# Feature-crossing kernel (DLRM tower): the start of the table look-up re-ordered, the loads of the final layers moved later

## The chip, the cores and the metric

The kernel runs on one core of a Trainium2 chip. The core has engines that run side by side and wait for each other through semaphores: TensorE (PE) multiplies matrices, VectorE (DVE), ScalarE (ACT) and GpSimd (POOL) do elementwise work, SyncE (SP) issues data transfers (DMAs). ACT and POOL issue DMAs too, each on a queue of its own; all queues share 16 DMA engines. The metric is the device time of one execution in microseconds (us), lower is better.

## The reference, cut to what matters

For 512 samples, 32 ids each pick a row of 16 floats from one of 32 tables. The 32 x 16 block of a sample goes through three crossing layers and a small dense network (MLP):

```
x0 = stack([tbl_f[ids[:, f]] for f in range(32)], axis=1)      # 512 x 32 x 16
xk = x0
for W in (W0, W1, W2):                                         # 32 x 32 x 64, 32 x 64 x 64 twice
    xk = relu(einsum('bmd,bhd,mhk->bkd', x0, xk, W))
    outs.append(sum(xk, axis=2))                               # 512 x 64
h = concatenate(outs + [dense_ctx], axis=1)                    # 512 x 208
h = relu(h @ W_top1 + b_top1); h = relu(h @ W_top2 + b_top2)
y = h @ W_top3
```

All is float32.

## The kernel before, in words

**Units.** The samples are worked off in nine units: units 0 and 1 of 32 samples, units 2 to 8 of 64. A unit has 16 columns per sample, so 512 or 1024 columns. A unit goes through these steps: its table rows are gathered (POOL, one indirect DMA per 128 rows, line 415, into `gath`); PE turns the gathered block round (`transpose_x0`, line 858); ACT copies it out of PSUM and writes it to a scratch in HBM (`copy_x0`, lines 547 to 560, tensor `x_scratch` in the profile); SP reads it back in several layouts: `load_rep` (line 324, `x0rep`), `load_own` (line 336, the first 12 of 16 shifted copies, `x0sh_own`, double buffered over the units), `load_far` (line 331, `x0far`), `load_shared` (line 336, the last 4 shifted copies, `x0sh_shared`, one buffer). For a unit of 64 samples these are 0.5 MB, 6 MB, 0.13 MB and 2 MB. The first of these loads waits until all parts of the unit's store have landed (`wait_stored`).

**Layers.** For each layer DVE multiplies the shifted copies with the layer's input, two chunks at a time: layer 0 at line 697 (two products per unit, the first waits for the first two copies, the second for the next two), layer 1 at line 710 (eight products), layer 2 at lines 721 and 726, in place. POOL does four or five chunks of layer 2 (line 448). PE multiplies each product with the weights (line 837) and adds the `x0far` part of layer 0 (line 888, after POOL's product at line 441). ACT moves results (lines 495 and 506). On DVE the order is layer 1 of unit p, layer 0 of unit p+1, layer 2 of unit p. POOL, between its other work, issues 13 gathers per unit of 64 ahead of time, in program order.

**The look-up.** For units 2 to 8 the rows of six small fields (1000 rows each) are not gathered. Their six tables (`tab_sb`) are loaded whole, in two DMAs (line 362), and the ids of these fields are loaded broadcast to 128 partitions in three DMAs of two fields each (line 358, `ids_late`, 448 KB each). Per field j there are five steps: `take_lo(j)` (DVE, line 767, low bits of the ids), `take_run(j)` (DVE, line 775, a one-hot of the run of 16 rows), `find_run(j)` (PE, line 981, one-hot times table), `take_row(j)` (DVE, line 783, picks the row within the run), `find_row(j)` (PE, line 987, adds it into the output). Before, DVE does all six `take_lo` first, and PE turns unit 0 round after `find_row(1)`. The mask of the low bits lies in the PSUM tile `aux`, which `copy_rep(0)` on ACT (line 576) overwrites. PE runs 24 dummy products ahead of the look-up (`keep_busy`, line 844) and 6 behind it. Layer 0 of unit 0 follows on PE.

**The MLP's constants.** Eight DMAs on SP (lines 383 to 391, 1.0 MB together) stand between `load_shared(1)` and the loads of unit 2. PE and ACT wait for them before they begin with unit 3.

Each engine works off its own instructions in the order written; so does SP with its DMAs, including the waits in front of them.

Of the kernel before, what the change touches and what calls it, by code (L numbers as in the profile page):

```python
# [11 lines left out]
P = 128  # L12
M = 32
D = 16
K = 64
# [21 lines left out]
LOOK = len(LOOKED)  # L37
# [38 lines left out]
def build(nc, fold, row_base, dense_t, ids, ids_late, look, table, w0_fwd, w0_bwd, far_mask, w1, w2, w_top1, b_top1, w_top2, b_top2, w_top3, eye, y):  # L76
# [3 lines left out]
    ND = dense_t.shape[0]  # L80
    C1 = H1 // P
    C2 = H2 // P
    NZ = 3
# [3 lines left out]
    with ExitStack() as ctx:  # L87
# [25 lines left out]
        wt1_sb = sb("wt1_sb", [P, 2, H1])  # L113
        fold_sb = sb("fold_sb", [P, K])
# [200 lines left out]
        def _(sp):  # L315
# [39 lines left out]
            sp.dma_start(look_sb, look).then_inc(look_in, 16)  # L355
            for j in range(0, LOOK, 2):
                src = bass.AP(ids_late.tensor, LATE * j, [[0, P], [1, 2 * LATE]])
                sp.dma_start(late_sb[:, LATE * j:LATE * j + 2 * LATE], src).then_inc(late_in[j // 2], 16)
            first = (table.shape[0] - LOOK * LOOK_ROWS) * D
            for at, n in ((0, LOOK_P - LOOK_P % 16), (LOOK_P - LOOK_P % 16, LOOK_P % 16)):  # L360
                src = bass.AP(table.tensor, first + P * at, [[P, n], [LOOK_ROWS * D, LOOK], [1, P]])
                sp.dma_start(tab_sb[at:at + n].rearrange("p (f r) -> p f r", r=P), src).then_inc(tab_in, 16)
            sp.dma_start(mask_sb[:], far_mask).then_inc(w0_in, 16)
            sp.dma_start(w0_sb[:, 0:N0 + 1, :], w0_fwd).then_inc(w0_in, 16)
# [17 lines left out]
            load_shared(1)  # L382
            sp.dma_start(wt1_sb[:, 0, :], w_top1[0:2 * K, :]).then_inc(mlp_in, 16)
            sp.dma_start(wt1_sb[0:K + ND, 1, :], w_top1[2 * K:NZ * K + ND, :]).then_inc(mlp_in, 16)
            sp.dma_start(fold_sb[:], fold).then_inc(mlp_in, 16)
            sp.dma_start(wt2_sb[:], w_top2.rearrange("(c p) n -> p c n", p=P)).then_inc(mlp_in, 16)
            sp.dma_start(wt3_sb[:], w_top3).then_inc(mlp_in, 16)
            sp.dma_start(wt1_sb[K + ND:K + ND + 1, 1, :], b_top1).then_inc(mlp_in, 16)
            sp.dma_start(bt2_sb[:], b_top2).then_inc(mlp_in, 16)
            sp.wait_ge(ones_set, 1)  # L390
            sp.dma_start(mlp_in_2d[K:K + ND, :, :], dense_t.rearrange("n (i b) -> n i b", b=P)).then_inc(mlp_in, 16)
            for p in range(NU - 1):
                if p:
                    load_shared(p + 1)
                if p + 2 < NU:
                    if p == 0:
                        sp.wait_ge(looked_stored, 16)
                    wait_stored(p + 2)
                    load_rep(p + 2)
                    load_own(p + 2, 0)  # L400
                    load_far(p + 2)
                    for g in range(1, NL - 1):
                        load_own(p + 2, g)


# [84 lines left out]
        def _(act):  # L490
# [80 lines left out]
            def copy_rep(p):  # L571
                act.wait_ge(rep_in, 16 * (p + 1))
                if p:
                    act.wait_ge(ring_ready, layer0_turn(p - 1, G0 - 1) + 1)
# [96 lines left out]
        def _(dve):  # L671
# [115 lines left out]
            dve.wait_ge(lo_ready, 1)  # L787
            for j in range(LOOK):
                take_lo(j)
            dve.wait_ge(look_in, 16)  # L790
            take_run(0)
            for j in range(1, LOOK):
                take_run(j)
                take_row(j - 1)
            take_row(LOOK - 1)
# [37 lines left out]
        def _(pe):  # L833
# [161 lines left out]
            find_run(0)  # L995
            for j in range(1, LOOK):
                find_run(j)
                find_row(j - 1)
                if j == 2:
                    transpose_x0(0)  # L1000
            find_row(LOOK - 1)
# [132 lines left out]
```

## Time and profile before

| | us |
|---|---|
| median of 3 runs | 337.85 (337.3 to 339.36) |
| the profiled execution | 338.76 |
| its span in the profile | 337.0 |

| engine | busy us | share of the span |
|---|---|---|
| PE | 313.8 | 93% |
| DVE | 298.6 | 89% |
| POOL | 224.0 | 66% |
| ACT | 94.2 | 28% |

The span is the time from the first to the last recorded instruction; 1.76 us of the execution lie around it. Busy time is that of instructions that compute; waits and DMA issues are not in it. The DMA queue of SP is called q1 in the profile, that of ACT q10, that of POOL q0.

### The profile page before, as it was taken

What the parts mean: (1) busy time and instruction counts of PE and PEld (TensorE: products, weight loads), DVE (VectorE), ACT (ScalarE), POOL (GpSimd) and SP (SyncE); (2) the same over time, 40 slices, a digit from 0 to 9 for tenths busy, and PEclk for the clock granted to TensorE, in tenths of its full rate; (3) what the DMA queues carried; (4) which work ended last, traced back from release to release, by engine and by line L of the source; (5) the groups of instructions that cost most, each with busy time, mean ns of one, the idle gap of its engine ahead of it and who ended that gap; (6) DMA issues with size and microseconds to landing.
All of it is one profiled execution on the core that took longest, in us unless ns stands there. A gap on an engine that the chain in (4) does not pass through costs nothing.

```text
span 337.0 us, 4549 instructions
## 1 busy us (share of the span) xinstructions
PE 313.8 (93%) x1778; PEld 145.9 (43%) x1778; DVE 298.6 (89%) x191; ACT 94.2 (28%) x184; POOL 224.0 (66%) x231
## 2 busy tenths in 40 slices
PE   5795779879989999999999999999999999999997
PEld 5443446327323335343344356533343364443236
DVE  1763969799999999999999999999999999996970
ACT  1000143223038012902082116410550137004212
POOL 4777529779765987798859873988585105920860
PEclk9898599959999999999999999999999999999999
DMA  6539899998598779478927695579635971400000
GB/s 175 109 69 348 265 328 329 365 407 320 184 411 341 262 267 409 165 269 328 416 96 264 237 410 200 200 255 405 252 123 213 424 336 64 187 2 0 0 2 0
DMA packets 24746, 79.49 MB, mean 236 GB/s; under 512 B 11666, under 2 KB 16948, under 8 KB 19477
## 3 DMA queue, kind: packets, MB, share of 16 engines
q1 hardware_dynamic: 13965, 76.74, 60.3%
q10 hardware_dynamic: 7336, 1.58, 2.3%
q0 software_dynamic: 3424, 0.88, 1.8%
q8 instruction: 14, 0.23, 0.3%
q14 instruction: 7, 0.06, 0.0%
HBM read 77.61 MB, written 1.57 MB: 235 GB/s over the span
## 4 chain that ended last, share of the span: by engine, by line
PE 57%; DMA 21%; DVE 8%; issue 6%; SPq 2%; POOL 2%; ACT 2%; ACTq 1%; DVEq 0%; POOLq 0%
PE acc L837 43%; DMA x_scratch<-x_t 6%; DMA x0far<-x_scratch 5%; DMA x0sh_own<-x_scratch 4%; PE x_ps L837 3%; DMA gath<-table,rows_sb 3%; DVE ring L697 3%; PE aux L963 2%; DMA x0sh_own<-ids_late 2%; POOL gath L415 2%; DMA x0rep<-x_scratch 2%; DVE x0sh_shared L726 2%; PE acc L888 1%; DVE x0sh_own L726 1%; ACT x_ps L495 1%
## 5 line engine op out<-in xcount | busy, mean ns | idle before, releaser
L837 PE MATMUL acc<-ring,w_sb 128*64 128x512 f32 (+1 forms) x720 | 150.6, 568 | 13.3 <-DVE ring L697 10.6
L415 POOL DMA_INDIRECT gath<-table,rows_sb x107 | 102.3, 956 | 32.7 <-issue 26.4
L448 POOL TENSOR_TENSOR x0sh_own<-x0sh_own,x_sb 128x1024 f32<-128x1024 f32 (+1 forms) x40 | 85.2, 2166 | 43.5 <-ACT x_sb L495 43.5
L710 DVE TENSOR_TENSOR ring<-x0sh_own,x_ps 128x2048 f32<-128x2048 f32 (+1 forms) x54 | 106.6, 2041 | 0.3 <-ACT x_ps L495 0.3
L837 PEld LDWEIGHTS acc<-ring,w_sb 128*64 128x64 f32 x720 | 60.6, 142 | 94.9 <-issue 69.0
L837 PE MATMUL acc<-x0sh_own,w_sb 128*64 128x512 f32 (+1 forms) x384 | 75.6, 542 | 0.3 <-DVE x0sh_own L726 0.3
L726 DVE TENSOR_TENSOR x0sh_own<-x0sh_own,x_ps 128x2048 f32<-128x2048 f32 (+1 forms) x34 | 63.7, 1933 | 0.0
L495 ACT ACTIVATE x_ps<-acc 64x512 f32<-64x512 f32 (+1 forms) x70 | 36.9, 527 | 76.3 <-PE acc L837 55.9
L837 PEld LDWEIGHTS acc<-x0sh_own,w_sb 128*64 128x64 f32 x384 | 26.8, 137 | 42.6 <-issue 34.1
L697 DVE TENSOR_TENSOR ring<-x0sh_own,aux 128x2048 f32<-128x2048 f32 (+1 forms) x18 | 36.3, 2044 | 9.5 <-DMA x0sh_own<-x_scratch 7.2
L710 DVE TENSOR_TENSOR ring<-x0sh_shared,x_ps 128x2048 f32<-128x2048 f32 (+1 forms) x18 | 36.0, 2040 | 0.0
L424 POOL TENSOR_TENSOR relu_z<-relu_z 128x128 f32<-128x128 f32 (+2 forms) x48 | 26.3, 547 | 6.6 <-ACT relu_z L506 4.6
L837 PE MATMUL acc<-x0sh_shared,w_sb 128*64 128x512 f32 (+1 forms) x128 | 26.8, 540 | 0.0
L506 ACT ACTIVATE relu_z<-acc 128x512 f32<-128x512 f32 (+1 forms) x26 | 14.3, 548 | 40.8 <-PE acc L837 40.2
L726 DVE TENSOR_TENSOR x0sh_shared<-x0sh_shared,x_ps 128x2048 f32<-128x2048 f32 (+1 forms) x11 | 20.6, 1892 | 2.8 <-ACT x_ps L495 2.8
L495 ACT ACTIVATE x_sb<-relu_z 64x512 f32<-64x512 f32 (+1 forms) x36 | 20.9, 581 | 1.3
L721 DVE TENSOR_TENSOR x0sh_shared<-x0sh_shared,x_ps 128x1024 f32<-128x1024 f32 (+1 forms) x16 | 16.8, 1082 | 1.2 <-ACT x_ps L495 1.2
L576 ACT ACTIVATE aux<-x0rep 128x512 f32<-128x512 f32 x16 | 9.0, 593 | 26.3 <-DMA x0rep<-x_scratch 26.2
L441 POOL TENSOR_TENSOR x0far<-x0far 128x128 f32<-128x128 f32 (+1 forms) x8 | 3.6, 444 | 16.3 <-DMA x0far<-x_scratch 10.0
L844 PE MATMUL acc<-ident 128*128 128x128 f32 x66 | 10.1, 317 | 3.6 <-DMA ident<-eye 3.6
L837 PEld LDWEIGHTS acc<-x0sh_shared,w_sb 128*64 128x64 f32 x128 | 9.8, 137 | 7.6 <-issue 5.1
L844 PEld LDWEIGHTS acc<-ident 128*128 128x128 f32 x66 | 9.6, 230 | 4.1 <-DMA ident<-eye 3.6
(66 smaller groups left out, 151.9 us busy)
## 6 DMA issues: line engine op xcount, KB each, us to landing
x0sh_own<-x_scratch SPq DMA_DIRECT2D x14, 2048.0 KB, 16.7
x0sh_own<-x_scratch SPq DMA_DIRECT2D x18, 1024.0 KB, 8.3
x0sh_shared<-x_scratch SPq DMA_DIRECT2D x7, 2048.0 KB, 8.1
x0rep<-x_scratch SPq DMA_DIRECT2D x7, 512.0 KB, 3.7
x0sh_own<-x_scratch SPq DMA_DIRECT2D x4, 512.0 KB, 5.6
x0sh_shared<-x_scratch SPq DMA_DIRECT2D x2, 1024.0 KB, 9.5
gath<-table,rows_sb POOLq DMA_INDIRECT x107, 6.1
x0sh_own<-ids_late SPq DMA_DIRECT2D x3, 448.0 KB, 5.8
```

The lines of the kernel that those rows point to most:

```text
L415: pool.indirect_dma_start(out=gath[p % 2][:, D * jj:D * jj + D], out_offset=None, in_=table, in_offset=bass.IndirectOffsetOnAxis(ap=rows_s ...
L424: nc.gpsimd.tensor_tensor(out, a, b, ALU.add).then_inc(then, 1)
L448: nc.gpsimd.tensor_tensor(chunk, chunk, x2_sb[:, 0:width(p)], ALU.mult).then_inc(p2_pool, 1)
L495: last = nc.scalar.activation(x[64 * half:64 * half + 64, step * t:step * t + n], src[64 * t:64 * t + 64, 0:n], ACT.Relu)
L506: nc.scalar.activation(relu_z[l][:, 0:n], src[:, 0:n], ACT.Relu).then_inc(acc_read, 1)
L576: last = nc.scalar.activation(aux[:, TILE * t:TILE * t + TILE], x0rep[:, TILE * t:TILE * t + TILE], ACT.Copy)
L697: nc.vector.tensor_tensor(ring_slot(p, turn), x0_chunks(p, GC * n, GC), over(aux, p, GC), ALU.mult).then_inc(ring_ready, 1)
L710: nc.vector.tensor_tensor(by_tile(ring_slot(p, turn), p), by_tile(x0_chunks(p, GC * g, GC), p), over_tiles(x1_ps, p, GC), ALU.mult).then_i ...
L721: nc.vector.tensor_tensor(half, half, x2_half, ALU.mult).then_inc(p2_dve, 1)
L726: nc.vector.tensor_tensor(chunk, chunk, over_tiles(x2_ps, p, n), ALU.mult).then_inc(p2_dve, 1)
L837: last = nc.tensor.matmul(to[64 * t:64 * t + 64, 0:n], w, prod[:, n * t:n * t + n], start=start, stop=stop)
L844: nc.tensor.matmul(to[:, 0:P], ident[:], ident[:], start=True, stop=True)
```

## The change

Three places are edited. SP issues the first third of the late ids, then the two table DMAs, then the other two thirds. DVE and PE work the look-up field by field: DVE does `take_lo` of fields 0 and 1, `take_run` of both, and then, for each further field, `take_row` of the field two before, `take_lo` and `take_run`; PE turns unit 0 round after `find_row(2)`; and `copy_rep(0)` on ACT now also waits until all six `take_lo` are done. The eight MLP loads go behind the x0 loads of unit 2.

```diff
-            for j in range(0, LOOK, 2):
+            def load_late(j):
                 src = bass.AP(ids_late.tensor, LATE * j, [[0, P], [1, 2 * LATE]])
                 sp.dma_start(late_sb[:, LATE * j:LATE * j + 2 * LATE], src).then_inc(late_in[j // 2], 16)
+
+            load_late(0)
             first = (table.shape[0] - LOOK * LOOK_ROWS) * D
             for at, n in ((0, LOOK_P - LOOK_P % 16), (LOOK_P - LOOK_P % 16, LOOK_P % 16)):
                 src = bass.AP(table.tensor, first + P * at, [[P, n], [LOOK_ROWS * D, LOOK], [1, P]])
                 sp.dma_start(tab_sb[at:at + n].rearrange("p (f r) -> p f r", r=P), src).then_inc(tab_in, 16)
+            for j in range(2, LOOK, 2):
+                load_late(j)
...
             load_shared(1)
-            sp.dma_start(wt1_sb[:, 0, :], w_top1[0:2 * K, :]).then_inc(mlp_in, 16)
...
-            sp.wait_ge(ones_set, 1)
-            sp.dma_start(mlp_in_2d[K:K + ND, :, :], dense_t.rearrange("n (i b) -> n i b", b=P)).then_inc(mlp_in, 16)
             for p in range(NU - 1):
...
                     for g in range(1, NL - 1):
                         load_own(p + 2, g)
+                    if p == 0:
+                        sp.dma_start(wt1_sb[:, 0, :], w_top1[0:2 * K, :]).then_inc(mlp_in, 16)
...
+                        sp.dma_start(mlp_in_2d[K:K + ND, :, :], dense_t.rearrange("n (i b) -> n i b", b=P)).then_inc(mlp_in, 16)
...
                 act.wait_ge(rep_in, 16 * (p + 1))
-                if p:
+                if p == 0:
+                    act.wait_ge(lo_ready, LOOK + 1)
+                else:
                     act.wait_ge(ring_ready, layer0_turn(p - 1, G0 - 1) + 1)
...
-            for j in range(LOOK):
-                take_lo(j)
+            take_lo(0)
+            take_lo(1)
             dve.wait_ge(look_in, 16)
             take_run(0)
-            for j in range(1, LOOK):
+            take_run(1)
+            for j in range(2, LOOK):
+                take_row(j - 2)
+                take_lo(j)
                 take_run(j)
-                take_row(j - 1)
+            take_row(LOOK - 2)
             take_row(LOOK - 1)
...
             find_run(0)
-            for j in range(1, LOOK):
+            find_run(1)
+            for j in range(2, LOOK):
+                find_row(j - 2)
+                if j == 4:
+                    transpose_x0(0)
                 find_run(j)
-                find_row(j - 1)
-                if j == 2:
-                    transpose_x0(0)
+            find_row(LOOK - 2)
             find_row(LOOK - 1)
```

The changed kernel's lines are numbered some 4 to 10 higher, so line 981 becomes 991, line 987 becomes 997 and line 858 becomes 868.

PE at the start of the program, before: 24 dummy products, then the look-up (981 is `find_run`, 987 `find_row`) and the turning round of unit 0 (858).

```order
L844 MATMUL acc<-ident 128x128 x24
L981 MATMUL x_ps<-x0sh_own 128x448 x2
L987 MATMUL x_ps<-x0sh_own 96x448
L981 MATMUL x_ps<-x0sh_own 128x448
L987 MATMUL x_ps<-x0sh_own 96x448
L858 MATMUL aux<-ident,gath 64x128 x2
```

PE at the same place in the change.

```order
L854 MATMUL acc<-ident 128x128 x24
L991 MATMUL x_ps<-x0sh_own 128x448 x2
L997 MATMUL x_ps<-x0sh_own 96x448
L991 MATMUL x_ps<-x0sh_own 128x448
L997 MATMUL x_ps<-x0sh_own 96x448
L991 MATMUL x_ps<-x0sh_own 128x448
L997 MATMUL x_ps<-x0sh_own 96x448
L868 MATMUL aux<-ident,gath 64x128 x2
```

Seven look-up products now stand ahead of the turning round of unit 0, where five stood.

SP around the loads of unit 2, before (383 to 391 are the MLP loads, 324, 336 and 331 the loads of unit 2, the last row is `load_shared(2)`).

```order
L336 DMA x0sh_shared<-x_scratch 128x1x2048 [waits p2_used]
L383 DMA wt_sb<-w_top 128x512
...
L391 DMA mlp_in_2d<-dense_t 16x512 [waits ones_set]
L324 DMA x0rep<-x_scratch 128x1x1024 [waits rep_copied,x0_stored0,looked_stored]
L336 DMA x0sh_own<-x_scratch 128x1x2048 [waits p2_used]
L336 DMA x0sh_own<-x_scratch 128x1x2048
L331 DMA x0far<-x_scratch 128x2x128 [waits far_used]
L336 DMA x0sh_own<-x_scratch 128x1x4096 [waits p2_used] x2
L336 DMA x0sh_shared<-x_scratch 128x1x4096 [waits p2_used]
```

SP at the same place in the change.

```order
L336 DMA x0sh_shared<-x_scratch 128x1x2048 [waits p2_used]
L324 DMA x0rep<-x_scratch 128x1x1024 [waits rep_copied,x0_stored0,looked_stored]
L336 DMA x0sh_own<-x_scratch 128x1x2048 [waits p2_used]
L336 DMA x0sh_own<-x_scratch 128x1x2048
L331 DMA x0far<-x_scratch 128x2x128 [waits far_used]
L336 DMA x0sh_own<-x_scratch 128x1x4096 [waits p2_used] x2
L400 DMA wt_sb<-w_top 128x512
...
L408 DMA mlp_in_2d<-dense_t 16x512 [waits ones_set]
L336 DMA x0sh_shared<-x_scratch 128x1x4096 [waits p2_used]
```

The eight MLP loads now stand ahead of `load_shared(2)` instead of ahead of the loads of unit 2.

## Rows read from the trace of the kernel before

**Rows 1.** Busy time by stretch; columns: stretch, length, engines, TensorE clock, DMA, GB/s

```profile
80.00:100.00 20.00, 19.13 (x114) 7.91 (x112) 20.00 (x10) 2.76 (x7) 14.94 (x23) 1.00 0.85 308
```

**Rows 2.** The chain of waits: start, duration, what it was

```profile
15.06 1.52 PE x_ps L987 x2
...
17.97 0.75 PE x_ps L987 x2
18.72 0.39 PE aux L858 x4
...
19.87 2.33 DMA x_scratch<-x_t
...
57.97 6.55 DMA x0rep<-x_scratch
...
82.70 6.29 DMA x_scratch<-x_t
```

**Rows 3.** PE in order of time: start, duration; in brackets the idle time before

```profile
3.60 7.46 PE L844 MATMUL acc<-ident 128*128 128x128 f32 x48 [3.60 <-DMA ident<-eye]
13.01 2.05 PE L981 MATMUL x_ps<-x0sh_own 125*128 125x448 f32 x4 [1.95 <-DVE x0sh_own L775]
```

**Rows 4.** DVE in order of time, the look-up

```profile
7.89 2.21 DVE L767 TENSOR_TENSOR x0sh_own<-x0sh_own,aux 128x448 int32<-128x448 int32 x4 [4.12 <-DMA x0sh_own<-ids_late]
...
14.04 0.68 DVE L783 SCALAR_TENSOR_TENSOR x0sh_own<-x0sh_own,x_ps 128x448 f32<-128x448 int32 x1 [0.58 <-PE x_ps L981]
```

**Rows 5.** DVE in order of time, layer 0 of units 2 and 3

```profile
67.37 2.29 DVE L697 TENSOR_TENSOR ring<-x0sh_own,aux 128x2048 f32<-128x2048 f32 x1 [2.32 <-issue]
70.30 2.29 DVE L697 TENSOR_TENSOR ring<-x0sh_own,aux 128x2048 f32<-128x2048 f32 x1 [0.65 <-DMA x0sh_own<-x_scratch]
...
97.29 4.47 DVE L697 TENSOR_TENSOR ring<-x0sh_own,aux 128x2048 f32<-128x2048 f32 x2
```

**Rows 6.** The three id loads (line 358), issue to landing; SP's table issues

```profile
DMA to landing us min/median/max: 5.2/5.8/7.5
...
4.04 2.20 SPq L362 DMA_DIRECT2D x0sh_own<-table  x2
```

**Rows 7.** The eighth gather of POOL, and gathers' landing until 30 us

```profile
12.50 1.18 POOL L415 DMA_INDIRECT gath<-table,rows_sb  x1 [0.30 <-issue]
...
DMA to landing us min/median/max: 2.3/2.4/5.6
```

**Rows 8.** Busy time by stretch, as rows 1

```profile
15.00:16.00 1.00, 1.00 (x3) 0.50 (x3) 1.00 (x3) 0.00 (x0) 0.77 (x1) 0.50 0.09 8
58.00:59.00 1.00, 1.00 (x12) 0.65 (x10) 1.00 (x2) 0.38 (x1) 0.70 (x2) 1.00 0.97 309
90.00:91.00 1.00, 1.00 (x8) 0.44 (x6) 1.00 (x2) 0.00 (x0) 0.90 (x3) 1.00 0.73 135
107.00:108.00 1.00, 1.00 (x12) 0.71 (x14) 1.00 (x1) 0.97 (x3) 1.00 (x2) 1.00 0.81 344
```

**Rows 9.** SP's issues for unit 3 in order of time

```profile
89.01 0.51 SPq L324 DMA_DIRECT2D x0rep<-x_scratch  x1
89.57 1.25 SPq L336 DMA_DIRECT2D x0sh_own<-x_scratch  x2
```

**Rows 10.** These two own loads: issue to landing, first 6.0, second 8.3

```profile
DMA to landing us min/median/max: 6.0/7.1/8.3
```

**Rows 11.** DMA queues, 84 to 85 us: packets, MB, share of 16 engines

```profile
q1 hardware_dynamic: 24, 0.39, 99.5%
```

**Rows 12.** DMA queues, 86 to 87 us

```profile
q10 hardware_dynamic: 609, 0.15, 66.2%
```

**Rows 13.** POOL, and PE at line 858, in order of time

```profile
98.82 0.46 POOL L441 TENSOR_TENSOR x0far<-x0far 128x128 f32<-128x128 f32 x1 [1.33 <-DMA x0far<-x_scratch]
...
106.96 0.66 PE L858 MATMUL aux<-ident,gath 128*64 128x128 f32 x8 [0.61 <-DMA gath<-table,rows_sb]
...
141.07 0.66 PE L858 MATMUL aux<-ident,gath 128*64 128x128 f32 x8 [0.56 <-DMA gath<-table,rows_sb]
```

More of the change, by code:

```diff
@@ L382, in _ @@
             load_shared(1)
-            sp.dma_start(wt1_sb[:, 0, :], w_top1[0:2 * K, :]).then_inc(mlp_in, 16)
[L384 to L389, printed above, removed]
-            sp.wait_ge(ones_set, 1)
-            sp.dma_start(mlp_in_2d[K:K + ND, :, :], dense_t.rearrange("n (i b) -> n i b", b=P)).then_inc(mlp_in, 16)
             for p in range(NU - 1):
@@ L403, in _ @@
                         load_own(p + 2, g)
+                    if p == 0:
+                        sp.dma_start(wt1_sb[:, 0, :], w_top1[0:2 * K, :]).then_inc(mlp_in, 16)
+                        sp.dma_start(wt1_sb[0:K + ND, 1, :], w_top1[2 * K:NZ * K + ND, :]).then_inc(mlp_in, 16)
+                        sp.dma_start(fold_sb[:], fold).then_inc(mlp_in, 16)
+                        sp.dma_start(wt2_sb[:], w_top2.rearrange("(c p) n -> p c n", p=P)).then_inc(mlp_in, 16)
+                        sp.dma_start(wt3_sb[:], w_top3).then_inc(mlp_in, 16)
+                        sp.dma_start(wt1_sb[K + ND:K + ND + 1, 1, :], b_top1).then_inc(mlp_in, 16)
+                        sp.dma_start(bt2_sb[:], b_top2).then_inc(mlp_in, 16)
+                        sp.wait_ge(ones_set, 1)
+                        sp.dma_start(mlp_in_2d[K:K + ND, :, :], dense_t.rearrange("n (i b) -> n i b", b=P)).then_inc(mlp_in, 16)
         @block.gpsimd
```

## The prediction

> **What bounds the kernel now.** I first looked where the engines stop being idle. From 80 us on DVE is busy all of the time and PE 19.13 of 20 us [rows 1]: from there the two pace the kernel together, and time can be won only by bringing them to that state sooner, or lost by making them wait again. Then I read the chain of waits for what holds them up before [rows 2]. It is a relay. Unit 0 is turned round at 18.72 us, behind look-up products; its store takes 2.33 us; the loads of unit 2 are issued at 57.97 us and `x0rep` takes 6.55 us to land; the store of unit 3 takes 6.29 us after its last issue at 82.70. Last I read PE and DVE in order of time at the start and at layer 0 of units 2 and 3, and the DMA queues around the store of unit 3.
>
> **The look-up: minus 1.5 us at unit 0.** Before, PE's dummy products end at 3.60 + 7.46 = 11.06, then PE waits 1.95 us for the first one-hot until 13.01 [rows 3], because DVE does six `take_lo` first and the last third of the ids, the slowest of the three, takes 7.5 us to land [rows 6]. The first third lands before 7.89 [rows 4]. In the change DVE needs two `take_lo` (2.21/4 = 0.55 each) and two `take_run` (0.6 to 0.68, as the other row has it) after 7.89 [rows 4]: the one-hots are there at 9.6 and 10.2, so `find_run(0)` starts when the dummies end, at 11.06. The tables, then ahead of two thirds of the ids, must have landed by then; before, queued behind all of the ids, they held nothing up at 13.01 [rows 3], and each DMA here took 5.2 to 7.5 us [rows 6], so from an issue at 3.1 to 3.5 they land at 8.3 to 11.0.
>
> From 11.06 the two engines alternate. `take_row(0)` starts 1.03 us after the first product (13.01 to 14.04) [rows 3, 4]: 12.09. DVE then works row 0, lo 2, run 2, row 1, lo 3, run 3, row 2: five at 0.6 and two at 0.55 are 4.1, to 16.2. PE adds 0.15 for the hand-over and 0.75 for `find_row(2)` [rows 2]: unit 0 is turned round at 17.1 to 17.2 against 18.72. DVE paces this, as its three operations per field (1.75 us) are more than PE's two (1.5). The eighth gather of unit 0 is issued at 12.50 and lands 2.3 to 2.4 us later by most rows, 5.6 at the worst [rows 7]: 14.9, at the worst 18.1. The second third of the ids is issued behind the table's two DMAs, whose issue takes SP 2.20 us [rows 6], so from about 5.3; with 5.2 to 7.5 us to land it is there at 10.5 to 12.8, and it is wanted at 12.7: just in time. Taken: **1.5 us**; ends 0 (gathers at their worst) and 1.9 (the whole of PE's wait). The new wait of `copy_rep(0)` for all `take_lo` costs nothing: the last one is done at about 18.5, and `x0rep` of unit 0 is issued only after the store lands, at 22.2 before, 20.7 then. Were that cover gone, ACT would hold up layer 0 of unit 0.
>
> These 1.5 us pass through the relay of units 0 and 1: each store, load and product there waits for the one before. The end of the look-up on DVE (it moves by about 2.7 us) hides behind these loads, so nothing more comes from it.
>
> **The MLP loads: minus 3 us at unit 2.** Before, 1.02 MB of MLP constants sit ahead of the loads of unit 2 on SP's queue, and DVE waits 2.32 and 0.65 us at layer 0 of unit 2 [rows 5]. The issue of the loads itself waits for unit 2's store, which I leave where it is in the relay: 57.97 - 1.5 = 56.5. What loads take behind an empty queue is shown by unit 3: issued from 89.01, first own pair landed 89.57 + 6.0 = 95.6, second 90.2 (the two issues share 1.25 us) + 8.3 = 98.5 [rows 9, 10], so 6.6 and 9.5 us after the first issue. For unit 2 that gives 63.1 and 66.0. DVE is free at 67.37 - 2.32 - 1.5 = 63.55, and again at 65.85: both waits are gone but for 0.15 us. At this point DVE is 1.5 + 2.97 - 0.15 = **4.3 us** ahead of before. SP's eight issues themselves cost nothing: SP idles between the loads of unit 2 and `load_shared(2)`.
>
> **Unit 3: most of it is given back.** The megabyte has not gone, it stands ahead of `load_shared(2)` now. And the store of unit 3 does not get through while SP's queue moves a large load: between 84 and 85 us SP's queue holds 99.5% of the engines and ACT's queue moves nothing [rows 11], though the stores were issued by 82.70 [rows 2]; from 86 to 87 ACT's 609 packets go [rows 12], and the loads of unit 3 begin at 89.01 [rows 9], some 3.5 us after SP's queue ran dry, which I put at 85.5. So the question is when `load_shared(2)` is through. The loads of a unit of 64 take the queue from 90.3 (73% of the slice) to 107.8 [rows 8], 17.5 us; unit 2's are as many bytes and go from 56.5 + 1.25 = 57.75 to 75.25. The MLP's 1.02 MB at 309 GB/s, the rate of the slice in which they moved before [rows 8], take 3.3 us, with small packets at their slowest perhaps 4.4: to 78.6 or 79.7, 79.1 taken. `load_shared(2)`, queued by then, is 2.1 MB; at 0.39 MB per us [rows 11] that is 5.4 us: to 84.5, against 85.5. The stores of unit 3 are ready at about 80 and wait for that. So unit 3's loads begin **1.0 us** earlier (0 to 1.5), not 4.3.
>
> At layer 0 of unit 3 DVE had 1.0 us to spare: its second product began at 97.29 + 4.47/2 = 99.5 [rows 5], the load had landed at 98.5. DVE comes there 4.3 us early, finds the pairs landing at 94.6 and 97.5, and is then 99.5 - 97.5 = **2.0 us** ahead. PE loses a little more: POOL waits 1.33 us for `x0far` of unit 3, and PE then 0.61 us for the gathers that POOL issues behind it [rows 13]. `x0far` comes 1.0 earlier, so PE turns unit 4 round 1.0 earlier; of its next such wait, 0.56 us at unit 5 [rows 13], it gets back all, as POOL has caught up by then: 1.56. DVE at 2.0 and PE at 1.56 pace the rest together.
>
> **Sum.** About 1.7 us: 338.76 - 1.7 = 337.1 for an execution like the profiled one (337.0 of span, 1.76 around it). That execution lies 0.91 above the median of 337.85, so against the median the forecast is **336.1**. One per cent, 3.4 us, is about what a measurement can tell from no change.
>
> **A rule against the rows.** ACT's store waits out a whole large load [rows 11, 12]. The Trainium skill ("DMA: Bandwidth & Descriptors", section "Queues, rings and completion order") says that each DMA engine goes round the queues that have work, finishing a packet of one before it turns to the next. By that rule a store of ACT would get its turn between the small MLP transfers; the rows show no such case. It is the first rival's mechanism: 334.0 by the rule, 336.1 by the rows.
>
> **Rivals.** (1) *The store of unit 3 slips in ahead of `load_shared(2)`*, among the MLP transfers, or these last longer than I think. Then unit 3's loads come in time, DVE keeps 4.3, and PE gets 1.5 + 1.33 + 0.56 = 3.4: with the two together 3.9, **334.0**. For it: the stores are ready at about 80, `load_shared(2)` starts at 79.1 by my sum, and an error of a few us in either decides. Against it: all three stores must make it. 0.30. (2) *The look-up brings nothing*, as the gathers of unit 0 or the later two thirds of ids arrive late: without the 1.5 us, 336.1 + 1.5 = **337.6**. For it: the ids are just in time. 0.12. (3) *Slower*: PE falls to the lower clock in the look-up. Before, after its idle 1.95 us, PE had a granted clock of 0.50, that is 1.2 GHz, at 15 to 16 us [rows 8], and a step took 1.52 us against 0.75 [rows 2]. In the change seven steps stand ahead of unit 0; at 1.52 each from 11.06 they end at 21.7 against 18.72, 3.0 us later, and this goes down the relay in place of the 1.5 gained: 336.1 + 4.5 = **340.6**. It decides if the clock falls before 14 us. Against it: the idle time that preceded the fall is what the change removes. 0.12, and half of that above 1% if the ids are late too. The Trainium skill ("TensorE: Matmul & The Clock Gate", section "What's actually happening") says that the low clock is the default and that activity lifts it; the trace agrees, and by that rule the fall is unlikely here.
>
> **Numbers.** Forecast 0.46, rivals 0.30, 0.12, 0.12. The forecast's own range, with the look-up at 0.9 to 1.9 and the MLP at 3.3 to 4.4 us, is 335.2 to 337.2. The range for 8 in 10 takes in rivals 1 and 2 and some of 3: 333.4 to 338.4. Faster by over 1% needs 334.47 or less: most of rival 1 and a little of the forecast, 0.28. Slower by over 1%: 0.06. Within: 0.66.
>
> **What would show it.** PE's first `find_run` at 11.1 without a wait, unit 0 turned round at 17.2, granted clock 1.00 until then. The loads of unit 2 issued at about 56.5, and no DVE wait over 0.3 us at its layer 0. The loads of unit 3 issued at about 88, and there a new DVE wait of about 2 us and then 0.6 at layer 0 (none in rival 1, with an issue before 86). I am wrong if the look-up is slower than the dummies allow, if unit 2's store comes much sooner without the MLP traffic, or if a unit after 3 gives back more.

## The result: slower by 0.4 to 0.8 per cent, and the profile after

The changed kernel took 340.71 us (median of 11 runs, 339.62 to 342.67) against 337.79 us of the kernel before on the same chip (11 runs, 336.06 to 339.36): a ratio of **1.0076**, 95% interval 1.0046 to 1.0105. On another chip it was 1.0035 (0.9999 to 1.0071). The forecast was 336.1 us, a gain, with 333.4 to 338.4 as the range for 8 in 10; the measured median lies above it. The profiled execution took 341.05 us, with a span of 339.2.

The start, PE in order of time (start, duration, instruction, in brackets the idle time before it and what ended it); it answers [rows 3] and the first rows of [rows 2]:

```profile
3.80 8.40 PE L854 MATMUL acc<-ident 128*128 128x128 f32 x48 [3.80 <-DMA ident<-eye]
12.04 1.67 PE L991 MATMUL x_ps<-x0sh_own 125*128 125x448 f32 x4
...
15.84 0.92 PE L997 MATMUL x_ps<-x0sh_own 128*96 128x448 f32 x2
...
17.68 0.92 PE L997 MATMUL x_ps<-x0sh_own 128*96 128x448 f32 x2
18.52 0.44 PE L868 MATMUL aux<-ident,gath 128*64 128x128 f32 x4
```

PE's wait for the first one-hot is gone, and yet unit 0 is turned round (line 868) at 18.52, where it was at 18.65 by PE's own rows (18.72 in the chain of [rows 2]). The cause stands in DVE's rows of the same stretch, which answer [rows 4]:

```profile
8.91 1.27 DVE L782 SCALAR_TENSOR_TENSOR x0sh_own<-x0sh_own 125x448 f32<-125x448 int32 x2
12.99 0.68 DVE L790 SCALAR_TENSOR_TENSOR x0sh_own<-x0sh_own,x_ps 128x448 f32<-128x448 int32 x1 [2.81 <-PE x_ps L991]
...
14.84 0.68 DVE L790 SCALAR_TENSOR_TENSOR x0sh_own<-x0sh_own,x_ps 128x448 f32<-128x448 int32 x1
...
16.68 0.68 DVE L790 SCALAR_TENSOR_TENSOR x0sh_own<-x0sh_own,x_ps 128x448 f32<-128x448 int32 x1
```

The one-hots are ready at 10.2, and now DVE waits 2.81 us for PE, whose dummy products last until 12.2. From there each field takes 1.85 us (12.99, 14.84, 16.68), the sum of DVE's three operations.

DVE at layer 0 of units 2 and 3 (line 704), to be held against [rows 5]:

```profile
66.35 2.28 DVE L704 TENSOR_TENSOR ring<-x0sh_own,aux 128x2048 f32<-128x2048 f32 x1
68.98 2.29 DVE L704 TENSOR_TENSOR ring<-x0sh_own,aux 128x2048 f32<-128x2048 f32 x1 [0.35 <-DMA x0sh_own<-x_scratch]
97.60 2.29 DVE L704 TENSOR_TENSOR ring<-x0sh_own,aux 128x2048 f32<-128x2048 f32 x1 [1.77 <-DMA x0sh_own<-x_scratch]
100.57 2.29 DVE L704 TENSOR_TENSOR ring<-x0sh_own,aux 128x2048 f32<-128x2048 f32 x1 [0.69 <-DMA x0sh_own<-x_scratch]
132.55 4.47 DVE L704 TENSOR_TENSOR ring<-x0sh_own,aux 128x2048 f32<-128x2048 f32 x2
```

Here the waits moved from unit 2 to unit 3, as forecast. The last row, layer 0 of unit 4, began at 131.46 before: DVE is 1.09 us late there. SP's issues between units 2 and 3 (the duration is how long the issue itself holds SP), which answer [rows 9]:

```profile
62.21 0.59 SPq L400 DMA_DIRECT2D wt_sb<-w_top  x1
...
64.31 6.69 SPq L404 DMA_DIRECT2D wt_sb<-w_top  x1
71.04 3.28 SPq L405 DMA_DIRECT2D wt_sb<-b_top  x1
74.36 1.31 SPq L406 DMA_DIRECT2D bt_sb<-b_top  x1
75.72 1.68 SPq L408 DMA_DIRECT2D mlp_in_2d<-dense_t  x1
77.44 0.52 SPq L336 DMA_DIRECT2D x0sh_shared<-x_scratch  x1
89.72 0.52 SPq L324 DMA_DIRECT2D x0rep<-x_scratch  x1
```

The eight MLP issues hold SP from 62.21 to 77.40, and `load_shared(2)` goes in the very next row. The loads of unit 3 follow 12.28 us later, at 89.72; before, it was 9.99 us (79.02 to 89.01). The DMA queues in between, at 76 to 82, 82 to 83, 84 to 85 and 86 to 87 us (packets, MB, share of 16 engines), against [rows 11, 12]:

```profile
q1 hardware_dynamic: 1237, 1.95, 106.5%
...
q1 hardware_dynamic: 67, 0.36, 93.7%
...
q1 hardware_dynamic: 26, 0.43, 100.1%
...
q1 hardware_dynamic: 23, 0.20, 46.7%
q10 hardware_dynamic: 296, 0.07, 32.5%
```

Until 82 SP's queue (q1) moves 0.33 MB per us, in 1237 packets that are mostly small (the last of unit 2's loads among them), then the shared load at 0.36 to 0.43, and ACT's stores (q10) get their first packets at 86 to 87, although they were issued from 83.33 on. SP's queue runs dry within that microsecond (46.7%); before it did so between 85 and 86. Last, POOL and PE at units 3 to 5, against [rows 13]:

```profile
100.86 0.46 POOL L446 TENSOR_TENSOR x0far<-x0far 128x128 f32<-128x128 f32 x1 [1.94 <-DMA x0far<-x_scratch]
...
109.45 0.66 PE L868 MATMUL aux<-ident,gath 128*64 128x128 f32 x8 [2.01 <-DMA gath<-table,rows_sb]
...
143.36 0.66 PE L868 MATMUL aux<-ident,gath 128*64 128x128 f32 x8 [1.05 <-DMA gath<-table,rows_sb]
```

Unit 4 is turned round 2.49 us later than before, unit 5 2.29. That is the whole loss: from unit 5's turn to the end of the span it is 195.8 us here (339.2 - 143.36) and was 195.9 before (337.0 - 141.07).

### The profile page after: what moved, and what is told of

Its sections match the earlier page's. It is cut to its first block, busy times and chain, and to the rows that moved or that the text cites. A ratio compares the mean times of both kernels' runs of the same rounds, so it can differ in the third digit from the quotient of the medians.

```text
span 339.2 us, 4550 instructions
## 1 busy us (share of the span) xinstructions
PE 313.5 (92%) x1778; PEld 148.7 (44%) x1778; DVE 298.9 (88%) x191; ACT 94.3 (28%) x184; POOL 223.9 (66%) x231
## 4 chain that ended last, share of the span: by engine, by line
PE 53%; DMA 13%; POOL 12%; DVE 8%; issue 8%; ACT 3%; ACTq 1%; SPq 1%; DVEq 0%
PE acc L847 38%; POOL gath L420 7%; DMA x0sh_own<-x_scratch 5%; DMA x_scratch<-x_t 4%; POOL x0sh_own L453 3%; PE x_ps L847 3%; DMA gath<-table,rows_sb 3%; PE acc L854 3%; DVE ring L704 3%; PE aux L973 2%; ACT x_ps L500 2%; DVE x0sh_shared L733 2%; POOL relu_z L429 2%; PE acc L898 1%; DVE x0sh_own L733 1%
## 5 line engine op out<-in xcount | busy, mean ns | idle before, releaser
L847 PE MATMUL acc<-ring,w_sb 128*64 128x512 f32 (+1 forms) x720 | 147.6, 563 | 11.8 <-DVE ring L704 9.5
L847 PEld LDWEIGHTS acc<-ring,w_sb 128*64 128x64 f32 x720 | 61.9, 142 | 88.8 <-issue 64.0
L847 PE MATMUL acc<-x0sh_own,w_sb 128*64 128x512 f32 (+1 forms) x384 | 77.1, 549 | 2.0 <-POOL x0sh_own L453 1.7
L854 PE MATMUL acc<-ident 128*128 128x128 f32 x66 | 11.0, 338 | 3.8 <-DMA ident<-eye 3.8
L854 PEld LDWEIGHTS acc<-ident 128*128 128x128 f32 x66 | 10.5, 250 | 4.3 <-DMA ident<-eye 3.8
```

Source lines behind the costliest of these rows:

```text
L847: last = nc.tensor.matmul(to[64 * t:64 * t + 64, 0:n], w, prod[:, n * t:n * t + n], start=start, stop=stop)
L854: nc.tensor.matmul(to[:, 0:P], ident[:], ident[:], start=True, stop=True)
```

## The experiments

Two theories went into the first four runs. **A, the clock**: behind the earlier look-up PE idles 4.64 us before layer 0 of unit 0 (24.63 to 29.27), the granted clock falls to 0.50 (1.2 GHz; 1.00 is 2.4), and the relay of units 0 and 1 loses by it. **B, the queue**: the MLP megabyte, now ahead of `load_shared(2)`, holds up unit 3 by more than it gives at unit 2. The later runs look into what the first left over, the place of unit 0's transpositions in the look-up. The chips differ a little, so the ratio to the kernel before on the same chip counts:

| run | look-up | MLP loads behind | median us | before | ratio (95%) |
|---|---|---|---|---|---|
| after | new | x0 loads of unit 2 | 340.71 | 337.79 | 1.0076 (1.0046 to 1.0105) |
| e1 | new | `load_shared(1)` (as before) | 339.13 | 338.38 | 1.0000 (0.9963 to 1.0038) |
| e2 | old | unit 2 | 340.08 | 338.38 | 1.0030 (0.9987 to 1.0072) |
| e3 | old | unit 3 | 336.97 | 338.38 | 0.9964 (0.9931 to 0.9998) |
| e4 | new, 22 more dummies | unit 2 | 340.16 | 338.38 | 1.0033 (0.9997 to 1.0070) |
| e5 | new | unit 2 | 340.34 | 338.86 | 1.0035 (0.9999 to 1.0071) |
| e6 | new, early turn | unit 2 | 339.02 | 338.86 | 1.0007 (0.9972 to 1.0042) |
| e7 | new | unit 3 | 338.52 | 338.86 | 0.9987 (0.9953 to 1.0021) |
| e8 | new, early turn | unit 3 | 336.57 | 338.86 | 0.9930 (0.9891 to 0.9970) |
| e9 | new, early turn | `load_shared(1)` | 337.23 | 338.03 | 0.9972 (0.9941 to 1.0002) |
| e10 | as e8 | unit 3 | 335.60 | 338.03 | 0.9952 (0.9916 to 0.9989) |
| e11 | as e3 | unit 3 | 337.76 | 338.03 | 0.9996 (0.9964 to 1.0028) |
| e12 | as e8, 14 dummies for 24 | unit 3 | 335.40 | 338.03 | 0.9918 (0.9888 to 0.9948) |

One profiled execution of each gives the steps below (us; that of e11, at 342.42 us the longest of its 13 runs, is left out): PE's first look-up product, unit 0 turned round, SP's issue of `load_rep(2)`, of `load_shared(2)` and of `load_rep(3)`, DVE's layer 0 of unit 4, and the span.

| | first product | turned | rep(2) | shared(2) | rep(3) | layer 0 of unit 4 | span |
|---|---|---|---|---|---|---|---|
| before | 13.01 | 18.65 | 57.97 | 79.02 | 89.01 | 131.46 | 337.0 |
| after | 12.04 | 18.52 | 56.89 | 77.44 | 89.72 | 132.55 | 339.2 |
| e1 | 11.54 | 18.06 | 59.52 | 78.88 | 89.08 | 132.76 | 337.8 |
| e2 | 13.39 | 17.58 | 58.30 | 77.07 | 89.42 | 133.58 | 338.6 |
| e3 | 12.27 | 16.46 | 57.18 | 76.66 | 86.97 | 129.94 | 334.9 |
| e4 | 12.05 | 18.54 | 60.34 | 79.78 | 92.09 | 133.22 | 338.9 |
| e5 | 10.74 | 17.22 | 59.12 | 78.61 | 90.80 | 133.57 | 339.0 |
| e6 | 11.58 | 16.23 | 53.57 | 74.04 | 86.23 | 130.24 | 337.0 |
| e7 | 10.58 | 17.07 | 56.58 | 75.14 | 84.47 | 128.13 | 333.4 |
| e8 | 10.91 | 15.55 | 54.06 | 72.96 | 84.48 | 129.90 | 336.2 |
| e9 | 11.53 | 16.17 | 58.40 | 78.56 | 88.41 | 130.76 | 335.7 |
| e10 | 11.10 | 15.75 | 57.39 | 74.81 | 84.79 | 128.70 | 333.6 |
| e12 | 9.63 | 14.79 | 55.20 | 73.17 | 82.81 | 126.90 | 331.8 |

From layer 0 of unit 4 to the end they need 204.9 to 206.8 us (span less the column before it). The longest, 206.3 to 206.8, are those of after, e6 and e8, in which PE waits 1.05 to 1.40 us for gathers at unit 5's turn. From that turn on every one of them needs 195.8 to 196.2 us. So what the edits do is done by then, and the columns on the left say where.

**e1, the look-up alone.** The changed look-up, the MLP loads left where they were:

```diff
-            for j in range(0, LOOK, 2):
+            load_late(0)
...
+            for j in range(2, LOOK, 2):
+                load_late(j)
```

> The new look-up order alone, the MLP loads where they were before. Theory A (clock): the earlier end of the look-up leaves PE idle for longer (4.6 us against 3.2) ahead of layer 0 of unit 0, the granted clock falls for layer 0 of units 0 and 1, and the relay of stores and loads loses more than the look-up gains: 338.5 to 340, with the loads of unit 1 issued later than 40.3 us. Theory B (queue): all of the loss comes from the MLP loads ahead of load_shared(2), so this kernel is as fast as before or faster, 336 to 337.8.

Measured: 1.0000 of before. PE's rows:

```profile
11.54 1.67 PE L990 MATMUL x_ps<-x0sh_own 125*128 125x448 f32 x4
...
18.06 0.44 PE L867 MATMUL aux<-ident,gath 128*64 128x128 f32 x4
```

The first product needs no wait, but 6.52 us lie between it and the turn, as 6.48 in the changed kernel. Alone the look-up neither gains nor costs anything that this run can tell. Nor does the time decide between the theories: the median, 339.13, lies in A's range and above B's, and 0.75 us above that of the kernel before, while the ratio is 1.0000.

**e2, the MLP loads alone.** The old look-up, the MLP loads in the loop:

```diff
-            sp.dma_start(wt1_sb[:, 0, :], w_top1[0:2 * K, :]).then_inc(mlp_in, 16)
...
+                    if p == 0:
+                        sp.dma_start(wt1_sb[:, 0, :], w_top1[0:2 * K, :]).then_inc(mlp_in, 16)
```

> The MLP loads behind the x0 loads of unit 2, the look-up as before. Theory A: about as before, 337 to 338.5; the waits of DVE at layer 0 of unit 2 go and waits of about the same size come at unit 3. Theory B: slower by as much as the whole change or nearly, 339.5 to 341, with the loads of unit 3 issued 1.5 us or more later than 89.0 us.

Measured: 1.0030, its interval just reaching below 1. PE's look-up in the old order, in an execution whose granted clock stayed at 1.00 through it:

```profile
13.39 1.74 PE L982 MATMUL x_ps<-x0sh_own 125*128 125x448 f32 x4 [1.52 <-DVE x0sh_own L776]
...
17.58 0.44 PE L859 MATMUL aux<-ident,gath 128*64 128x128 f32 x4
```

SP's issues and DVE's layer 0 of units 2 and 3:

```profile
62.01 0.63 SPq L396 DMA_DIRECT2D wt_sb<-w_top  x1
...
64.20 6.57 SPq L400 DMA_DIRECT2D wt_sb<-w_top  x1
...
75.31 1.71 SPq L404 DMA_DIRECT2D mlp_in_2d<-dense_t  x1
77.07 0.52 SPq L336 DMA_DIRECT2D x0sh_shared<-x_scratch  x1
89.42 0.52 SPq L324 DMA_DIRECT2D x0rep<-x_scratch  x1
```

```profile
64.82 2.29 DVE L698 TENSOR_TENSOR ring<-x0sh_own,aux 128x2048 f32<-128x2048 f32 x1 [0.24 <-issue]
69.17 2.29 DVE L698 TENSOR_TENSOR ring<-x0sh_own,aux 128x2048 f32<-128x2048 f32 x1 [2.06 <-DMA x0sh_own<-x_scratch]
98.50 2.29 DVE L698 TENSOR_TENSOR ring<-x0sh_own,aux 128x2048 f32<-128x2048 f32 x1 [2.61 <-issue]
101.61 2.29 DVE L698 TENSOR_TENSOR ring<-x0sh_own,aux 128x2048 f32<-128x2048 f32 x1 [0.82 <-DMA x0sh_own<-x_scratch]
```

The same pattern as in the changed kernel: eight issues that hold SP for 15.0 us, `load_shared(2)` in the next row, unit 3's loads 12.35 us behind it, and at unit 3 waits of 2.61 and 0.82 us that the kernel before did not have. At unit 2 waits of 2.3 us in all are left.

**e3 and e11, the MLP loads behind unit 3.** As e2, with one figure changed:

```diff
-                    if p == 0:
+                    if p == 1:
```

> The look-up as before; the MLP loads behind the x0 loads of unit 3, so that nothing stands ahead of load_shared(2) that did not stand there. Both theories: the waits of DVE at layer 0 of unit 2 go (3 us) and none comes at unit 3. Theory B: 334.5 to 336, as the MLP's place is all that counts. Theory A: 335 to 337, as part of it goes to the state of PE's clock at units 1 and 2.

> The look-up of before, MLP loads behind unit 3's x0 loads: 0.9955 to 0.998 of before. If the changed look-up with its transpositions put back is worth its 0.9 us, 0.5 to 1.5 us above the run before this one; if it is worth nothing, within 0.5 us of it.

Measured: 0.9964, and 0.9996 on another chip. In the profile of e3 the loads of unit 3 come 10.31 us behind `load_shared(2)` again, and DVE has no wait there:

```profile
65.92 2.29 DVE L698 TENSOR_TENSOR ring<-x0sh_own,aux 128x2048 f32<-128x2048 f32 x1 [2.39 <-issue]
69.14 2.29 DVE L698 TENSOR_TENSOR ring<-x0sh_own,aux 128x2048 f32<-128x2048 f32 x1 [0.93 <-DMA x0sh_own<-x_scratch]
95.78 4.48 DVE L698 TENSOR_TENSOR ring<-x0sh_own,aux 128x2048 f32<-128x2048 f32 x2
```

But the waits at unit 2, which both theories had expected to go, stand there as before, 2.39 and 0.93, with no MLP packet anywhere near. In this execution they cannot have been the MLP's. e11 missed its 0.9955 to 0.998. It was 2.2 us above e10 beside it by the medians and 1.5 by the ratios, where 0.5 to 1.5 were expected for the look-up; their intervals overlap. In e11's profiled execution the clock fell in the look-up, as it had in that of the kernel before: 0.57 at 15 to 16 us and 0.50 from 16 to 18, behind an idle time of 2.32 us, and 5.63 us from the first product (13.98) to the turn (19.61).

**e4, dummies behind the look-up.** The changed kernel with more dummy products, to keep the clock up:

```diff
-            keep_busy(6, acc[1])
+            keep_busy(20, acc[1])
...
+                if p == 1:
+                    keep_busy(8, bank(1, 0))
```

> The whole change, with 20 in place of 6 dummy products of PE behind the look-up and 8 new ones ahead of layer 0 of unit 1, so that PE does not idle there. Theory A: the granted clock stays at 1.00 through layer 0 of units 0 and 1, the loads of unit 1 are issued before 40.3 us, and the time falls by 2 to 3.5 us, to 337 to 338.5. Theory B: the time stays at 340 to 341.

Measured: 1.0033, as e5. The granted clock (the column before the last two) at 27 to 33 us, in the changed kernel and in e4:

```profile
27.00:33.00 6.00, 3.60 (x16) 1.86 (x18) 2.58 (x3) 0.00 (x0) 4.64 (x5) 0.50 1.01 365
```

```profile
27.00:33.00 6.00, 2.95 (x31) 1.96 (x32) 2.58 (x3) 0.28 (x1) 4.67 (x5) 1.00 0.99 316
```

The dummies brought PE back to the upper level there, and unit 1 was turned round at 33.28 instead of 33.79; yet `load_rep(1)` was still issued at 41.25 (41.09 in the changed kernel). Theory A falls for this stretch: PE was not what unit 1's loads waited for. From 36 to 39 us the clock fell to 0.69 in e4 too.

**e5, the changed kernel again**, as the yardstick of the next three:

> The changed kernel itself, on the chip of the next three, as their yardstick. Both theories: 1.006 to 1.009 of before, that is 2.0 to 3.0 us over it; unit 0's rows turned round near 18.5 us, unit 1's loads of x0rep issued near 41.1 us, the four matrix loads of unit 3's layer 0 with VectorE waits of together 2 to 3.5 us. If it comes out within 0.3% of before, the first comparison's 1.0076 holds an offset of its chip, and the cost of the change is nearer to the 0.3% of the two single parts.

Measured: 1.0035, below the 1.006 to 1.009 expected, with an interval that just reaches 1. Its profile repeats the steps at unit 3: 78.61 to 90.80, 12.19 us. Which of the two ratios of the changed kernel is nearer to the truth stays open; their intervals overlap.

**e6, the turn one field earlier.** The transpositions of unit 0 back behind `find_row(1)`, where they stood before the change:

```diff
-                if j == 4:
+                if j == 3:
                     transpose_x0(0)
```

> The change with one line moved: the transpositions of unit 0's gathered rows stand behind find_row(1), as before the change, and not behind find_row(2). Theory of the place (the new look-up is no shorter, because VectorE needs 1.85 us for each field, and the transpositions wait behind one more field than before): turned round near 16.8 instead of 18.5 us, x0rep of unit 0 issued near 20.4 instead of 22.1, of unit 1 near 39.4 instead of 41.1; 1.0 to 1.7 us below the changed kernel on this chip. Theory of the queue alone (what is lost at units 0 and 1 is taken up again where unit 2 and 3 wait for loads that SP's queue sets): within 0.5 us of the changed kernel, with longer waits of VectorE at layer 0 of unit 2.

Measured: 1.0007, 1.3 us under e5 by the medians and 0.9 by the ratios, with intervals that overlap.

```profile
11.58 1.67 PE L991 MATMUL x_ps<-x0sh_own 125*128 125x448 f32 x4
...
16.23 0.44 PE L868 MATMUL aux<-ident,gath 128*64 128x128 f32 x4
```

4.65 us from first product to turn instead of 6.48, with no wait for the gathers, and `load_rep(1)` issued at 38.04 instead of 40.09. In the rows the theory of the place holds; the time alone could not show it.

**e7, MLP behind unit 3, and e8 and e10, both repairs.** The edits are those of e3 and e6 on the changed kernel.

> The changed look-up as it is, the MLP loads behind the x0 loads of unit 3 instead of unit 2. Theory of the queue: no wait of VectorE at layer 0 of unit 3, the wait for x0far of unit 3 on POOL near 1.5 us, 2.0 to 3.5 us below the changed kernel, 0.996 to 0.999 of before. Theory of the place alone (the loss sits in the look-up): 0 to 1 us below the changed kernel, still 1.004 or more of before.

> Both edits together: the changed look-up with the transpositions behind find_row(1), and the MLP loads behind the x0 loads of unit 3. If both theories hold, the gains add: 3.0 to 5.0 us below the changed kernel, 0.991 to 0.996 of before. If the loads of unit 2 and 3 take the look-up's gain back, it is the time of the run with the MLP loads moved alone, within 0.5 us.

> The kernel with both repairs (transpositions behind find_row(1), MLP loads behind unit 3's x0 loads) once more, on a chip that it shares with the next: 0.991 to 0.996 of before if its first result holds. If its 0.993 was an offset of the chip, 0.997 or more.

Measured: e7 0.9987, 1.8 us under e5 (2.0 to 3.5 were expected); e8 0.9930, 3.8 us under e5; e10 0.9952 on another chip. Together the two repairs give more than either alone (1.3 and 1.8 us alone, 3.8 together). Alone neither is clear of e5's interval; together they are, and with both the kernel beats the one before. e7's profile shows the step at unit 3 without the MLP:

```profile
75.14 0.51 SPq L336 DMA_DIRECT2D x0sh_shared<-x_scratch  x1
84.47 0.51 SPq L324 DMA_DIRECT2D x0rep<-x_scratch  x1
```

9.33 us, and DVE without a wait at layer 0 of unit 3. In the profile of e8 there are waits of 1.01 and 0.54 us, and 11.52 us between the two issues. There the queue isn't last: ACT's last store issue ended at 83.16, only 1.3 us before the loads.

**e9, early turn with the MLP loads at their old place.**

> The changed look-up with the transpositions behind find_row(1), the MLP loads at the place of before. Theory of the place: turned round 4.65 us behind the end of the dummies, so near 16 us, where the changed look-up needs 6.5 us and the look-up of before 4.2 us behind a first field that starts some 1.5 us later; 0.5 to 1.5 us below before, that is 0.996 to 0.9985. If the look-up's place is worth nothing without the MLP loads moved, because the store of unit 2 or 3 waits for SP's queue either way: 0.999 to 1.002. No wait of VectorE at layer 0 of unit 3 by either, loads of unit 3 issued 10 us behind the shared load ahead of them.

Measured: 0.9972, turned round at 16.17, 4.64 us behind the first product, and no wait of DVE at unit 3; as the theory of the place has it, though the interval still touches 1.

**e12, fewer leading dummies**, on top of both repairs:

```diff
-            keep_busy(24, acc[1])
+            keep_busy(14, acc[1])
```

> The kernel with both repairs and 14 leading dummy products instead of 24. Theory that the dummies' end sets the start of the look-up: the dummies end near 9.2, the first field starts when its one-hot is ready, 9.4 to 9.7, instead of 10.6 to 12, and unit 0 is turned round near 14.5, or near 15.5 where its eighth gather, issued at 12.5, has to be waited for; 0.5 to 1.2 us below the kernel with 24. Rival, the tables: they land after 10.5, PE waits for them, and the time stays within 0.4 us. Rival, the clock: with fewer dummies the granted clock falls to 0.50 in the look-up, a field costs PE 3 us instead of 1.85, unit 0 is turned round at 17 or later, 1 us or more slower than with 24.

Measured: 0.9918, the lowest ratio of all. The granted clock stays at 1.00 through the look-up.

```profile
3.72 4.88 PE L854 MATMUL acc<-ident 128*128 128x128 f32 x28 [3.72 <-DMA ident<-eye]
9.63 1.74 PE L991 MATMUL x_ps<-x0sh_own 125*128 125x448 f32 x4 [1.02 <-DMA x0sh_own<-table]
...
14.79 0.44 PE L868 MATMUL aux<-ident,gath 128*64 128x128 f32 x4 [0.38 <-DMA gath<-table,rows_sb]
```

The first product comes at 9.63, so in the kernels with 24 it was the dummies that set it. Behind them the tables are next (1.02 us of wait) and the gathers of unit 0 after that (0.38). The gain in time over e10, 0.34% by the ratios and 0.2 us by the medians, is within the intervals (0.5 to 1.2 us were expected); the 1.0 us at the turn is in the rows.

## Why the prediction was wrong

**The look-up term, minus 1.5 us, came to nothing.** The mechanism went as written: no wait for the one-hot, PE at the upper clock, DVE setting the pace, and the ids and gathers in time. From first product to turn I had about 6.1 us, the rows say 6.5. What failed is what this was held against, at both ends. I took the 18.72 of one execution as the old look-up's time, while my own rows showed that in this execution the clock had dropped to 0.50 at 15 to 16 us and a step took 1.52 us [rows 8, 2]. I used that row for a rival, and not for the baseline. Without the drop the old order goes from its first product to the turn in 4.19 us (e2 13.39 to 17.58, e3 12.27 to 16.46), not 5.64. And I took 11.06 of the same execution as the end of the dummies, where the first product came at 10.58 to 12.05 in the five executions with the new order, at 12.04 in the profile after. So the change starts the look-up earlier, by 1.5 us on the means of the table (12.89 to 11.39), and puts 2.3 us more in front of the turn: one more field on DVE (1.83 us, the turn's place in e6 against e5) and a third DVE operation in the fields ahead of it (0.46). The means of the turn are 17.56 for the old order (3 executions), 17.88 for the new (5), 15.93 with the early turn (4). With e11's execution, in which the clock dropped too, the old order's mean is 18.08; either way the two are within 0.4 us. The drop is therefore not an accident of one execution: of the four with the old order it came in the two in which PE had idled longest before the first product (1.95 and 2.32 us, against 1.52 and 0.95). Rival 2, that the look-up brings nothing, came true, by another mechanism than its late ids or gathers. Rival 3 did not: the clock stayed at 1.00 through the look-up, and that its 340.6 lies next to the measured 340.71 is a coincidence.

**The MLP loads at unit 2, minus 3 us, came only by a chance of order.** In the profile after, the forecast holds: unit 2's loads issued at 56.89 (56.5 said), waits of 0 and 0.35. But in e5, the same kernel, they are issued at 59.12 and DVE waits 2.23 and 0.68 us, and in e3 the waits are there without any MLP traffic. What differs is whether unit 2's store gets through ahead of the 1 MB of `load_shared(1)`, a race of half a microsecond. In the profile after ACT issued its last store of unit 2 at 55.19 and SP `load_shared(1)` at 55.58, and unit 2's loads were issued 1.31 us behind that. In e5 the last store came at 54.27 behind a load issued at 53.52, and they were issued 5.60 us behind it. Of the ten executions of the table with the MLP loads moved, the store won in three (after, e6, e8: 1.28 to 1.59 us, waits of 0 to 0.35 us at unit 2) and lost in seven (5.3 to 7.1 us, waits of 1.40 to 4.61 in all). At the old place the eight issues do cost something when the store wins: in e1 it had no packet left from 56 on, and unit 2's loads were issued at 59.52, right behind the eighth issue. And even the profile after was only 1.3 us ahead at DVE's second product of unit 2 (68.98 against 70.30), not 4.3.

**Unit 3 gave back more than all of it; this is the step that failed on the change's own ground.** I had unit 2's loads on the queue from 57.75 to 75.25, the MLP through at 79.1, `load_shared(2)` at 84.5, and unit 3's loads 1.0 us earlier. SP's queue in the profile after, at 57 to 58, 58 to 59, 76 to 77 and 78 to 79 us:

```profile
q1 hardware_dynamic: 24, 0.20, 93.7%
...
q1 hardware_dynamic: 51, 0.42, 100.9%
...
q1 hardware_dynamic: 25, 0.41, 99.4%
...
q1 hardware_dynamic: 185, 0.30, 89.0%
```

From 57 to 60 us the queue moves 0.98 MB: by its size and its place that is `load_shared(1)`, issued at 55.58, and my sum did not have it ahead of unit 2's loads. These then take 17.5 us, as I had it, but from 60 to about 77.5, where the packets turn small. The MLP takes until 82, some 4.5 us, the upper end of what I allowed (4.4), and the shared load until 86.5, 2.0 us later than my 84.5 and about 0.8 later than before. The loads of unit 3 follow 3.2 us behind that (I had 3.5). So the step that failed is the start of unit 2's loads on the queue, 2.3 us too early; where the store loses the race, the same megabyte holds up their issue instead (59.12 in e5). In all five executions with the MLP at this place (after, e2, e4, e5, e6) unit 3's loads follow `load_shared(2)` by 12.2 to 12.4 us; with the MLP elsewhere (before, e1, e3, e7, e9, e10, e12) by 9.3 to 10.3, e8 apart, where the store was last. From the issue of unit 2's loads to that of unit 3's it is 32.0 us on the mean, 30.2 at the old place (before, e1, e9), 28.6 behind unit 3 (e3, e7, e8, e10, e12). So the move cost 1.8 us on this stretch, where my sum had 0.5 (56.5 to 88.0, against 31.04 before).

I also wrote that "SP's eight issues themselves cost nothing". In the kernel before they took 4.2 us. Now they stand behind all of unit 2's own loads, one of them blocks for 6.69 us and the eight for 15.2, and `load_shared(2)` cannot be issued before the last. PE had made its last use of the buffer's old content at about 75.9, so the issue at 77.44 came about 1.5 us late. But its data could not have moved before 82 anyway, behind the MLP's packets on the same queue: no run shows a cost of the blocking by itself. Behind unit 3 the issues block as well (5.54 and 3.98 us in e7), but there the last is issued at 101.28 and the next shared load only at 107.10.

**What followed was right in kind.** DVE's waits at unit 3 were forecast at about 2 and 0.6 us, and are 1.77 and 0.69. But they hold up a kernel that is 1.3 us ahead at unit 2 and not 4.3, so units 4 and 5 are turned round later by 2.49 and 2.29 us, not earlier by 1.0 and 1.56.

**The rule on the queues.** In the profile after, ACT's stores were issued from 83.33 on, and no packet of theirs moved before 86, while SP's queue held 93.7% and 100.1% of the engines; as in [rows 11, 12], a store issued behind a large load waits for its end. The Trainium skill ("DMA: Bandwidth & Descriptors", section "Queues, rings and completion order") has each engine take turns between queues packet by packet; these rows don't show that. At unit 2 of e4 the two queues did share: from 55 to 57 us 98 of ACT's packets went beside the load. Rival 1, which lived by it, did not happen: the stores came after the MLP's packets anyway.

**Still open**: what makes the clock drop in the old look-up in some executions (two of the four read here) and not in others; and why the first comparison gave 1.0076 and the second 1.0035, whose intervals overlap. The 2.2 us by which the profiled span is longer are there at unit 5's turn (2.29), but only in part accounted for: unit 3's loads were issued 0.71 us later than before (89.72 against 89.01), while POOL's product of their `x0far` came 2.04 us later (100.86 against 98.82). The first own pair took 7.2 us from issue to landing, where it took 6.0 [rows 10]; these further 1.3 us stay unexplained.

## What to carry to other kernels

Before a step is priced against a profiled execution, look whether that execution was hit there by something that others are not, such as a clock drop, and price it against more than one. When a DMA is moved on a queue, add up the bytes that stand ahead of each load on that queue at its new time, also those of loads that the edit doesn't touch: here the 1 MB of `load_shared(1)` was missing from the sum. An earlier start is worth nothing if the reordering puts more work ahead of the one output that others wait for; place that output first.

## What was not expected of the hardware

- The same eight loads were issued in 0.29 to 1.06 us each behind `load_shared(1)` alone, all eight in 4.2 us (kernel before). Behind the loads of a whole unit of 64 the fifth took 6.69 us in the profile after, and 5.20 to 6.57 us in those of e2 to e8, e10 and e12.
- Whether a store passes a large load of another queue depended on how far ahead it was issued, and not reliably. At unit 2, in the five executions with the last store issued 0.5 to 1.0 us behind `load_shared(1)` (e2, e3, e5, e9, e12), part of the store always moved only when the load was nearly over. In the eight with it issued 0.03 to 0.43 us ahead, the store went through in five (before, after, e1, e6, e8; but for its last 13 of 720 packets in the first) and still had packets to move over 4 us later in three (e4, e7, e10). In the profile after, it moved 396 packets from 55 to 56 and 195 from 56 to 57 us, while the load issued at 55.58 had moved one by then. Those of unit 3, issued 5.9 us behind their load, moved none until it was nearly over.
- The 24 leading dummy calls (48 products in the records) took 6.99 us in e7 and 8.57 in e4, at a granted clock of 1.00 all along in both. PE works them off at 5 to 8 in a microsecond at first and at 10 to 12 later; the faster rate begins at about 7 us in e5 and e7 and at about 10 in the profile after and in e4. The spread is as large as what the look-up was to gain, and nothing here explains it.
